# Two row tiles between the layers moved beside the gate, and an output projection in pieces of 256 columns

### What is the reference?

```python
def bit_linear(x, w, b, dim_in):
    x_norm = simple_rms_norm(x, dim_in)      # x / rms * dim**-0.5
    x_q = activation_quant(x_norm)           # clip(round(x * 127 / max|x|)) * max|x| / 127, by row
    w_q = jnp.sign(w) * jnp.mean(jnp.abs(w))
    return jnp.einsum('bsd,od->bso', x_q, w_q) + b

xn = _layernorm(x)
# recurrent branch: hs from a scan over time, y = sum_n hs * C
gate = sigmoid(xn @ Wg + bg)
y_full = (y + xn * Dp) * gate
s = y_full @ Wo                              # output projection, 2048 x 2048
# feed-forward branch
h = bit_linear(xn, w1, b1, 2048)             # 2048 -> 8192
h = gelu(h)
g = silu(bit_linear(h, w2, b2, 8192))        # 8192 -> 2048
out = x + s * g
```

### What does the change do?

During the 16 gate steps VectorE and ScalarE also work on rows: after each gate step VectorE takes two row steps (`ROW_DVE`) and ScalarE those up to `ROW_ACT`, so that tiles 0 and 1 are finished and tile 2 is scaled and through GELU when the gate ends. TensorE turns the two tiles in the middle or at the end of gate steps 7, 8, 13, 14 and 15. The sigmoid is written back in place in PSUM, so that gate step c waits for `yf_done` of step c - 2 and not for the sigmoid, and the spread uses one pair of banks instead of two. The total for the first layer's scale is formed behind gate step 0. The load of `b1B` is split into four parts that alternate with the parts of tile 0's load. The output projection works in eight pieces of 256 columns with four buffers (pieces 2 to 7 share two of them); its 32 groups now stand among tiles 2 to 5. Four `k2c` buffers are used for the first two tiles, three after that. Some small tensors change place.

```diff
+    ROW_DVE = [0] + [2 * c for c in range(1, 16)]
+    ROW_ACT = [0, 1, 3, 6, 8, 8, 10, 14, 18, 20, 22, 24, 24, 28, 32, 36]
+    TURN_MID = {7: (0, 0), 8: (0, 2), 14: (1, 1), 15: (1, 3)}
+    TURN_END = {7: (0, 1), 8: (0, 3), 13: (1, 0), 14: (1, 2)}
+    def wo_ahead(t):
+        return {2: range(0, 5), 3: range(7, 14), 4: range(16, 23), 5: range(25, 32)}.get(t, range(0))
+    def wo_between(t, j):
+        return {(2, 0): 5, (2, 2): 6, (3, 0): 14, (3, 2): 15, (4, 0): 23, (4, 2): 24}.get((t, j))
...
-        k2c = [sb(f"k2c{i}", (134 + 2 * i) * KB, 1024, BF16) for i in range(2)]
-        WoB = [sb("WoB0", 142 * KB, 16 * 512, BF16), sb("WoB1", 190 * KB, 16 * 512, BF16)]
+        k2c = [sb(f"k2c{i}", (134 + 2 * i) * KB, 1024, BF16) for i in range(4)]
+        WoB = [sb(f"WoB{i}", at * KB, 16 * 256, BF16) for i, at in enumerate((142, 150, 190, 198))]
...
-            e.dma_start(out=b1B[:], in_=b1B_hbm).then_inc(b1_in, 16)
             for t in range(8):
                 for c in range(4):
-                    if t >= 1:
+                    if t == 0:
+                        e.dma_start(out=b1B[:, c * 2048:(c + 1) * 2048],
+                                    in_=b1B_hbm[:, c * 2048:(c + 1) * 2048]).then_inc(row_in[c], 16)
+                    else:
                         e.wait_ge(q2_done, 8 * (t - 1) + 2 * c + 2)
...
# ScalarE
+            for c in range(16):
+                e.wait_ge(pg_done, c + 1)
+                e.activation(out=gate_banks(c), in_=gate_banks(c), func=AF.Sigmoid, bias=bgc[:, c:c + 1]).then_inc(gt_done, 1)
+                for j in range(ROW_ACT[c - 1] if c else 0, ROW_ACT[c]):
+                    row_step(j)
...
# VectorE
+            for c in range(16):
+                e.wait_ge(pyb_done, c + 1)
+                if c >= 1:
+                    e.wait_ge(yf_done, c)
+                e.scalar_tensor_tensor(out=sf[:], in0=xnT_ow[:, c * TOWN:(c + 1) * TOWN], scalar=Dpc[:, c:c + 1],
+                                       in1=spread_banks(), op0=ALU.mult, op1=ALU.add).then_inc(sf_done, 1)
+                e.wait_ge(sf_done, c + 1)
+                e.wait_ge(gt_done, c + 1)
+                e.tensor_mul(yfB[:, c * TOWN:(c + 1) * TOWN], sf[:], gate_banks(c)).then_inc(yf_done, 1)
...
+                for j in range(ROW_DVE[c - 1] if c else 0, ROW_DVE[c]):
+                    row_step(j)
+            for j in range(ROW_DVE[15], 13 * 8):
+                row_step(j)
...
# TensorE, gate(c)
-                    e.wait_ge(gt_done, c - 1)
+                    e.wait_ge(yf_done, c - 1)
...
+                    if k == 7 and c in TURN_MID:
+                        turn_rows(*TURN_MID[c])
...
-                    e.wait_ge(sf_done, c - 1)
+                    e.wait_ge(sf_done, c)
...
# TensorE, wo_group(u): four groups for each piece p = u // 4
-                for k in range(16):
-                    m = e.matmul(wo_bank(u), yfB[:, k * TOWN + t * 128:k * TOWN + (t + 1) * 128],
-                                 WoB[db % 2][:, k * 512:(k + 1) * 512], start=(k == 0), stop=(k == 15))
+                for h in range(2):
+                    t = 2 * (u % 4) + h
+                    for k in range(16):
+                        m = e.matmul(wo_bank(u)[:, h * 256:(h + 1) * 256], yfB[:, k * TOWN + t * 128:k * TOWN + (t + 1) * 128],
+                                     wo_place(p)[:, k * 256:(k + 1) * 256], start=(k == 0), stop=(k == 15))
...
+            for t in range(2, 8):
+                for u in wo_ahead(t):
                     wo_group(u)
+                for j in range(4):
+                    turn_rows(t, j)
+                    if wo_between(t, j) is not None:
+                        wo_group(wo_between(t, j))
...
# GpSimd, the issues of the projection's weights
+            def wo_load(p):
+                if p >= 4:
+                    e.wait_ge(wo_done, 4 * (p - 1))
+                if p >= 2:
+                    e.wait_ge(wo_in[p % 2], 16 * (p // 2))
```

More of the change, by code:

```diff
@@ L158, in build_program @@
         a1col = sb("a1col", 1664, 24, F32)
[L159 to L165, removed]
+        alphas = sb("alphas", 1760, 4, F32)
+        aw1 = sb("aw1", 206 * KB, 128, F32)
+        onesf = sb("onesf", 206 * KB + 512, 128, F32)
+        hs = sb("hs", 207 * KB + 512, 24, F32)
+        maskc = sb("maskc_t", 207 * KB + 608, 1, F32)
+        pexp = sb("pexp", 207 * KB + 640, 2, F32)
+        bnb = sb("bnb", 207 * KB + 672, 24, F32)
         etmp = sb("etmp", 4 * KB, 512, F32)
@@ L327, in w1_ready, with wo_place, k2c_place @@
             return w1_in[i % 3], 16 * (i // 3 + 1)
-        def wo_of(t):
-            return range((0, 10, 18, 25, 32)[min(t, 4)], (10, 18, 25, 32, 32)[min(t, 4)])
+        def wo_place(p):
+            return WoB[p] if p < 2 else WoB[2 + p % 2]
         def wo_bank(u):
             return bank((0, 1, 2, 3, 6, 7)[u % 6])
+        def k2c_place(n):
+            return k2c[n % 4] if n < 16 else k2c[n % 3]
         def by_chunks(dst, i, half):
@@ L579, in wo_evict @@
                 e.wait_ge(sev_done, u + 1)
-                e.dma_start(out=s_hbm[u], in_=sev[u % 3][:]).then_inc(s_out[u % 3], 16)
-            for t in range(8):
-                us = list(wo_of(t))
+                p, t = u // 4, 2 * (u % 4)
+                e.dma_start(out=s_hbm[8 * (p // 2) + t:8 * (p // 2) + t + 2, :, 256 * (p % 2):256 * (p % 2) + 256
+                                      ].rearrange("t p c -> p t c"),
+                            in_=sev[u % 3].rearrange("p (t c) -> p t c", t=2)).then_inc(s_out[u % 3], 16)
@@ new lines, in gelu, with square @@
+            def gelu(t, c):
+                rc = row[:, c * 2048:(c + 1) * 2048]
+                e.wait_ge(z_done, 4 * t + c + 1)
+                e.activation(out=rc, in_=rc, func=AF.Gelu).then_inc(ge_done, 1)
+            def square(t, c):
+                n = 4 * t + c
+                e.wait_ge(ge_done, n + 1)
+                if n >= 1:
+                    e.wait_ge(sq2_done, n)
+                if c == 0 and t >= 1:
+                    e.wait_ge(hst, 6 * t)
+                if c == 0 and t >= 2:
+                    e.wait_ge(tp_done, 8 * t)
+                e.activation(out=k2T[t][:, 0:2048] if t < 2 else sqd[:], in_=row[:, c * 2048:(c + 1) * 2048],
+                             func=AF.Square, accum_out=hs[:, c:c + 1]).then_inc(sq2_done, 1)
@@ new lines, in evict_k2, with row_step @@
+            def evict_k2(t, p):
+                n = 8 * t + p
+                if p == 0 and t == 4:
+                    e.wait_ge(wo_done, 8)
+                if p == 0 and t == 5:
+                    e.wait_ge(wo_done, 32)
+                e.wait_ge(tp_done, n + 1)
+                e.activation(out=k2T[t][:, p * 1024:(p + 1) * 1024], in_=bank_bf(4 + n % 2), func=AF.Copy).then_inc(tev_done, 1)
+            def row_step(j):
+                t, i = j // 16, j % 16
+                if i < 4:
+                    gelu(t, i)
+                elif i < 8:
+                    square(t, i - 4)
+                else:
+                    evict_k2(t, i - 8)
@@ L588, in _ @@
-                    e.activation(out=rc, in_=rc, func=AF.Gelu).then_inc(ge_done, 1)
+                    if t > 2:
+                        gelu(t, c)
+                    for u in WO_GELU.get((t, c), ()):
+                        wo_evict(u)
                 for c in range(4):
[L590 to L599, removed]
+                    square(t, c)
                 if t == 7:
@@ L603, in _ @@
                         e.activation(out=sg2[q][:], in_=w2f[q][:], func=AF.Sign).then_inc(sgn2, 1)
-                for u in us:
+                for u in WO_SQUARE.get(t, ()):
                     wo_evict(u)
@@ L617, in _ @@
                 for p in range(8):
-                    n = 8 * t + p
-                    e.wait_ge(tp_done, n + 1)
-                    e.activation(out=k2T[t][:, p * 1024:(p + 1) * 1024], in_=bank_bf(4 + n % 2), func=AF.Copy).then_inc(tev_done, 1)
+                    evict_k2(t, p)
+                    for u in WO_TURN.get((t, p), ()):
+                        wo_evict(u)
             def silu(v):
@@ L815, in _, with z_step, largest, row_factors @@
             e.tensor_sub(yhl[32:64], pm[32:64, 3072:4096], yhl[32:64]).then_inc(ylo_set, 1)
[L816 to L840, removed]
+            def z_step(t, c):
+                rc = row[:, c * 2048:(c + 1) * 2048]
+                e.wait_ge(row_in[c], 16 * (t + 2))
+                e.scalar_tensor_tensor(out=rc, in0=rc, scalar=a1col[:, t:t + 1], in1=b1B[:, c * 2048:(c + 1) * 2048],
+                                       op0=ALU.mult, op1=ALU.add).then_inc(z_done, 1)
+            def largest(t, c):
+                e.wait_ge(ge_done, 4 * t + c + 1)
+                e.reduce_max(out=hs[:, 4 + c:5 + c], in_=row[:, c * 2048:(c + 1) * 2048], axis=AX.X,
+                             apply_absolute_value=True).then_inc(mx_done, 1)
+            def row_factors(t):
                 e.wait_ge(mx_done, 4 * t + 4)
@@ L857, in _, with rounding @@
```

(89 more changed lines are left out.)

66 lines of the change are left out of this document (25 added, 41 removed).

### Where does the old version spend its time?

One profiled execution on the slowest core, in us unless ns is written; L12 is line 12 of the kernel. 1 busy time (PEld: TensorE's weight loads), 2 busy tenths in 40 slices (PEclk: granted clock), 3 DMA queues, 4 the chain that ended last, 5 costly groups with the idle time before them and its releaser, 6 DMA issues.

```text
span 1612.1 us, 18995 instructions; the slowest of 8 cores (1600.7 to 1612.1 us)
## 1 busy us (share of the span) xinstructions
PE 1349.7 (84%) x6466; PEld 603.1 (37%) x6466; DVE 998.2 (62%) x886; ACT 844.8 (52%) x736; POOL 66.4 (4%) x108
## 2 busy tenths in 40 slices
PE   3799899999999999997997792216999999999816
PEld 1344444433333333343443442113444444444302
DVE  7753565389999999632366688887335546412335
ACT  5643555189999999411155678887223233223231
POOL 1110000000000000000000000000001000020000
PEclk9999999999999999999999895557999999999958
DMA  9977668255555655595268554445447667659998
GB/s 307 328 224 205 211 216 261 71 181 195 203 189 201 201 187 180 131 248 91 40 126 193 171 170 172 160 133 187 165 155 287 230 220 283 232 166 286 307 277 232
DMA packets 97022, 323.33 MB, mean 201 GB/s; under 512 B 9488, under 2 KB 17680, under 8 KB 74080
## 3 DMA queue, kind: packets, MB, share of 16 engines
q1 hardware_dynamic: 56064, 224.41, 42.4%
q0 software_dynamic: 17024, 55.65, 14.4%
q10 hardware_dynamic: 23840, 42.07, 7.0%
HBM read 283.56 MB, written 56.62 MB: 211 GB/s over the span
## 4 chain that ended last, share of the span: by engine, by line
PE 51%; DMA 16%; issue 13%; DVE 11%; ACT 7%; SPq 1%; ACTq 1%; POOL 0%; DVEq 0%; POOLq 0%
PE pm L1103 21%; PE pm L943 11%; PE pm L1027 6%; DMA zb<-S2sc 6%; DVE d L768 4%; PE pm L1076 4%; PE pm L1012 3%; DMA row<-S1sc 3%; PE pm L990 2%; DMA w1f<-w1blk 1%; DMA WgB<-Wg 1%; PE pm L1091 1%; ACT k2T L598 1%; DVE d L776 1%; DVE ev L668 1%
## 5 line engine op out<-in xcount | busy, mean ns | idle before, releaser
L1103 PE MATMUL pm<-sg,k2T 128*128 128x512 bf16 x2048 | 447.3, 382 | 42.2 <-ACT sg L635 40.9
L943 PE MATMUL pm<-sl,k1T 128*128 128x512 bf16 x2048 | 463.9, 383 | 20.7 <-ACT k1T L495 20.7
L1103 PEld LDWEIGHTS pm<-sg,k2T 128*128 128x128 bf16 x2048 | 201.2, 98 | 288.0 <-issue 49.8
L943 PEld LDWEIGHTS pm<-sl,k1T 128*128 128x128 bf16 x2048 | 195.1, 98 | 286.6 <-issue 70.0
L635 ACT ACTIVATE sg<-w2f 128x2048 bf16<-128x2048 f32 x62 | 118.3, 1908 | 235.4 <-PE pm L1103 218.2
L878 DVE TENSOR_REDUCE aw<-w2f 128x1 f32<-128x2048 f32 x64 | 145.6, 2284 | 139.1 <-DMA w2f<-w2blk 139.1
L1091 PE MATMUL pm<-eyeb_t,k2c 128*128 128x128 bf16 x512 | 52.3, 275 | 126.2 <-DVE k2c L870 100.4
L442 ACT ACTIVATE sl<-w1f 128x2048 bf16<-128x2048 f32 x64 | 121.6, 1900 | 14.5 <-DMA w1f<-w1blk 9.0
L1076 PE MATMUL pm<-WoB,yfB 128*128 128x512 bf16 x512 | 117.0, 392 | 8.3 <-ACT sev L578 7.6
L1027 PE MATMUL pm<-xnT_ow,WgB 128*128 128x512 bf16 x512 | 114.6, 382 | 8.2 <-DMA WgB<-Wg 8.2
L661 DVE TENSOR_REDUCE aw<-w1f 128x1 f32<-128x2048 f32 x48 | 108.8, 2266 | 0.1
(11 more groups left out here) (108 smaller groups left out, 1256.2 us busy)
## 6 DMA issues: line engine op xcount, KB each, us to landing
w1f<-w1blk SPq DMA_DIRECT2D x80, 1024.0 KB, 6.6
w2f<-w2blk SPq DMA_DIRECT2D x64, 1024.0 KB, 6.0
S1sc<-ev ACTq DMA_DIRECT2D x128, 256.0 KB, 3.9
row<-S1sc SPq DMA_DIRECT2D x32, 1024.0 KB, 7.9
w2f<-w2blk POOLq DMA_DIRECT2D x16, 1024.0 KB, 10.4
xt<-x_sh POOLq DMA_DIRECT2D x8, 1024.0 KB, 7.6
WgB<-Wg POOLq DMA_DIRECT2D x16, 512.0 KB, 6.3
WoB<-Wo POOLq DMA_DIRECT2D x4, 2048.0 KB, 24.0
```

The costliest lines, as they stand in the source:

```text
L943: m = e.matmul(bank(n % 4), k1T[:, k * TOWN + t * 128:k * TOWN + (t + 1) * 128], sl_of(ib)[:, k * 512:(k + 1) * 512], start=(k == 0), stop ...
L1103: m = e.matmul(bank(t), k2T[t][:, ic * 128:(ic + 1) * 128], sg2[q % 4][:, c * 512:(c + 1) * 512], start=(ic == 0), stop=(ic == 63))
```

### How fast was the old version?

| what | value |
| --- | --- |
| time, median of 3 | 1619.66 us (1615.98 to 1620.71) |
| profiled execution, its own time | 1613.67 us |
| its span on the slowest core (core 5) | 1612.1 us |
| spans of the 8 cores | 1600.7 to 1612.1 us |
| granted TensorE clock, mean by core | 0.926 to 0.930 |
| TensorE matmul busy | 1349.7 us, 84% |
| VectorE busy | 998.2 us, 62% |
| ScalarE busy | 844.8 us, 52% |
| first gate matmul starts | 673.3 us |
| last gate step's `yfB` starts | 805.35 us |
| second product's stage starts | about 1109 us |

### What did the forecast say?

Between gate and second product the row chain on VectorE and ScalarE, not TensorE, set the pace; the second product would start near 820 + 195 + 24 = 1039 us, not 1109, saving 70: 1549 us, 1526 to 1578 in 8 of 10 cases.

### Faster or slower?

New time over old: 0.9643, so faster.

The changed kernel takes 1562.33 us (median of 4 runs: 1556.84, 1557.74, 1566.91 and 1643.09). Before, the median is 1620.18 us. The ratio is 0.9643, 95% interval 0.9591 to 0.9695: 3.6% faster, some 58 us. The profiled execution took 1556.84 us, its span is 1555.3 us.

A forecast was written before the change was run, and what follows sets the result against it.

The forecast's parts named there:

- The mechanism of the gain: Between gate and second product: two tiles and the third's scaling move into VectorE's 86.9 us idle in the gate; 70 us saved.
- the price of the output projection: Tiles 2 to 5: projection, 117.0 us on TensorE, no longer hidden; TensorE some 16 us over row chain, narrower pieces perhaps 8.
- forecast 15 us longer: Gate: moved row work, 128 transposes and row loads beside the gate weights add 15 us, so it ends near 820 us.
- two row steps a gate step: Gate: moved row work near 5 us a step; with the gate operations VectorE needs about 7.9 us, TensorE 7.5.
- forecast 195 us and 24 us on top: Behind the gate: tile 2 about 25 us, five tiles of 34 us, together 195; 24 more until the second product near 1039.
- some 16 us over the row chain: Tiles 2 to 5: projection and half of the transposes (26 us) make TensorE set the pace, some 16 us over the chain.
- The 8 us: Projection behind the gate: narrower pieces with their weight loads and smaller transfers add perhaps 8 us.
- Behind the second product's start: From the second product on: what follows is unchanged.
- The forecast's strongest way to a slower kernel: Gate becomes a chain over one spread bank, 12 us a step, projection pieces late; about 1630 us; slower had chance 0.04.
- The other rival: Projection, forecast of a follow-up: smaller pieces start it and free buffers earlier, bringing part of the gain; under 1610 us.

### Why was the prediction right, and which term was too small?

The forecast was 1549 us, 1526 to 1578; the kernel took 1562.3 us, 13 us above the likeliest case and inside the range. The mechanism of the gain was right. What the forecast had too small was the price of the output projection on the tiles left behind the gate, and its reason for that price was wrong. In what follows the stage is the time from the end of the gate to the start of the second product.

**The main cause.** The kernel became 58 us faster because two row tiles, and the scaling and GELU of a third, run on VectorE and ScalarE while TensorE computes the gate, where VectorE had been idle 86.9 us. With that overlap taken out and all else of the change kept, the kernel took 1628.9 us, 0.7% more than the kernel before; with it, 1562.3 us. In the mean of the 8 cores the second product started at 1107.5 us before, at 1113.1 us with the overlap taken out, and at 1048.2 us in the changed kernel. So the overlap is worth 64.9 us there, and the rest of the change costs about 5.6 us.

**The gate, forecast 15 us longer, ending near 820 us.** Right: on the profiled core its end moved from 806.6 to 818.3 us, and by 13.3 us in the mean of the cores; with the overlap taken out 3.6 us of these were still there. The forecast reckoned with two row steps a gate step and with transposes. Its figures for one step are off by a few tenths, and neither enters the sum: near 5 us and 2.5 us make 7.5 and not 7.9 for VectorE, and 114.6 and 9.6 us over 16 steps make 7.8 and not 7.5 for TensorE. Measured, VectorE was busy 103.9 us in the 16 steps, 6.5 us a step. Of the 12 us the turning on TensorE takes 8.5, and its products 2 (126.2 us against 124.2). Its waits are nearly as long as before, but for something else. In the program the scaling of tile 0's fourth piece stands ahead of the gate's `sf`: VectorE waited 8.3 us for that piece, `sf` ran at 720.1 us though its spread had been there since 704.2, and TensorE stood 9.5 us. The kernel before lost 8.2 us near the same place, waiting for gate weights; a stall changed its owner.

**ScalarE in the gate.** The forecast did not see that sigmoid and GELU take turns. The trace has 12 table loads of 1283 ns in the gate, against one before; 15.4 us on ScalarE, which is busy 79.6 us of 145. Of it little reaches the path, as far as the waits show: VectorE waited 3.8 us in all for a sigmoid, 0.7 before. The Trainium skill, "ScalarE: Activation LUTs", section "What ACT_TABLE_LOAD costs", states about 1283 ns for the load and about 1380 ns of draining for each switch to another set; on the load the trace agrees, the draining has no row of its own here.

**The tiles left, forecast 195 us and 24 us on top.** Here lies the error, 13.7 us. The stage took 232.7 us on the profiled core (818.3 to 1051.0 us), not 219. The step that failed is "TensorE therefore sets the pace there, some 16 us over the row chain, and the narrower pieces ... add perhaps 8 us". The 8 us had no row behind them. The whole term measured 37.7 us (232.7 - 195) instead of 24: tile 2 took 28 us for a forecast 25, tiles 3 to 5 took 136.2 us for 102, and tiles 6 and 7 together came within a microsecond of their 68. Its reason was wrong as well: TensorE did not set the pace. With half of the projection's products left out, which took 49 us of work from TensorE (70.0 us of products against 119.3), the stage became 2 us shorter, and TensorE waited 22.1 us for projection weights instead of 9.2.

What stood in its place can be read from VectorE's waits, in us, number and longest. First tiles 3 to 5 of the changed kernel (846.25 to 982.42 us, 136.2 us), then the same tiles of the kernel before, of which only tile 3 had projection groups among it (939.36 to 1040.51 us, 101.2 us):

```profile
DVE row L872 <- DMA row<-S1sc: 20.8, 8, 6.4
DVE hs L885 <- ACT sqd L617: 16.5, 3, 6.3
DVE k2c L913 <- PE pm L1125: 5.8, 6, 2.5
DVE k2c L913 <- ACT row L668: 3.1, 1, 3.1
...
DVE k2c L870 <- PE pm L1091: 5.5, 12, 1.3
DVE hs L845 <- ACT k2T L598: 3.7, 3, 1.2
DVE row L835 <- DMA row<-S1sc: 3.5, 5, 1.4
```

VectorE's own work is nearly the same (84.1 and 83.2 us). Of the 35 us that the three tiles became longer, 17.3 are waits for row pieces, 12.8 waits for ScalarE's squares, 3.1 a wait for ScalarE's part of the rounding, and 0.3 waits for TensorE's turning. The squares come late because the change moved the evictions too: in the kernel before all evictions of a tile stand behind its squares in ScalarE's program, and in the changed kernel four of them stand among the GELUs of each of the tiles 3, 4 and 5.

A wait in a trace is inferred, so each of the two large ones was also taken away, in a kernel of its own. Without the loads of the last four pieces, VectorE's waits for row pieces in the stage fell from 20.6 to 8.0 us (means of the 8 cores), those for squares rose from 21.0 to 24.1, and the stage was 9.6 us shorter. With twelve of ScalarE's evictions on VectorE, the waits for squares fell to 10.5 us, those for row pieces stayed (19.5), and the stage was only 4.6 us shorter: the twelve cost VectorE 8.2 us of work of its own. With half of the products, no loads and the moved evictions together it was 20.5 us shorter, more than the 16.3 us of the three alone. So late row pieces and, somewhat less, late squares are the two causes of the excess; how they act on each other was not separated.

**Transfers in tile 5.** The longest of the waits for row pieces can be followed in the trace of the changed kernel. GpSimd issues the loads of the projection's pieces and computes the power of each tile, in one order:

```profile
891.49 1.19 POOL L1264 DMA_DIRECT2D WoB<-Wo x1 [17.21 <-PE pm L1167]
915.20 0.56 POOL L1272 TENSOR_TENSOR hs<-hs,pexp 128x1 f32<-128x1 f32 x1 [22.52 <-DVE hs L887]
916.66 2.17 POOL L1264 DMA_DIRECT2D WoB<-Wo x1 [0.89 <-issue]
925.99 1.39 POOL L1264 DMA_DIRECT2D WoB<-Wo x1 [7.16 <-PE pm L1167]
```

Piece 6 needs groups 16 to 19 to be done. TensorE had them at 905.5 us:

```profile
891.36 14.14 PE L1167 MATMUL pm<-WoB,yfB 128*128 128x256 bf16 x128
```

but the load stands behind the power of tile 4 and went out at 916.66 us, with piece 7 at 925.99 and tile 5's four row pieces between 920.0 and 928.6 us. The DMA engines' busy tenths in 40 slices of 905 to 950 us:

```profile
DMA  7600000003540599999999999999999999999873
```

They stood idle from 907 to 915 us and were then at nine tenths or more from 921 to 947 us; the row pieces took 18.5 us to land in the median, where the median of all is 8.0 us. VectorE waited for all four, 14.2 us together, of which 6.4 us, for the first, lie ahead of the tile's first scaling and so in tile 4's time. The Trainium skill, "Trainium Kernel Development and Optimization", section "Key Constraints", says that transfers issued from the queues of different engines run on the same 16 DMA engines and interleave; the trace agrees, with 18.5 us against 8.0. That the missing loads shortened tile 4 from 47.1 to 40.4 us and tile 5 from 47.6 to 42.6 us supports this; issuing the piece ahead of the power was not tried, so its share stays argued.

**The clock.** Tiles 6 and 7 run at a granted clock of 0.50 of full speed, that is the lower level of 1.2 GHz, with TensorE busy 7.9 us of 32. The last tiles before had the same (0.50 in tile 6, TensorE busy 9.9 us of 36), and it was rightly left out of the sum.

**Behind the second product's start** nothing was forecast to change. From its first to its last matmul, mean of the cores, it took 485.4 us before and 488.3 us after, which is 3 us of the 59 given back (1107.5 - 1048.2 = 59.3).

**The rivals.** The forecast's strongest way to a slower kernel, a gate whose 16 steps take 12 us each, did not come. From one `sf` to the next the steps took 7.0 to 9.3 us, but for the two in which VectorE waited for tile 0's row pieces: these took 13.1 and 17.9 us. The other rival, that the pieces of 256 columns bring the gain, is refuted: put alone into the kernel before they took 1630.3 us in the one execution that can be compared as a whole, and over all executions its dies that can be compared were on average 0.9% slower than those of the kernel before. The narrow matmuls kept TensorE as busy as the wide ones (1024 of 256 columns 119.3 us, 512 of 512 columns 117.0).

### What carries over to other kernels?

Work for engines that are idle beside a stage bound by TensorE can be worth nearly its whole length: here the overlap took 74.6 us from the stage behind the gate and made the gate 9.7 us longer. But the length of what remains must be read again. A chain over several engines and the transfers need not run at the pace of the busiest one: taking 49 us of work from TensorE gave 2 us. Compare the waits of the engine that carries the chain with those of a stretch that is not held up; here that names the causes of nearly the whole excess. Where an engine's program both issues loads and takes part in a chain, look at which load stands behind which result, and where other work, here the evictions, stands ahead of a link of the chain.

### What did the runs show that was not expected?

- Leaving out half of the products of a stage in which TensorE was busy 136 of 164 us (818 to 982 us, 26.3 + 37.7 + 36.0 + 36.1) moved its end by 2.3 us. A busy share near 0.83 did not make it the pace-setter.
- In the kernel before two tiles with 25 us of projection matmuls each took 34.6 and 35.3 us, one to three us more than the tiles without any (32.7 to 33.4 us). In the changed kernel tiles with the projection took 41.5 to 47.6 us.
- The table loads of ScalarE, 12 of 1283 ns, show in VectorE's waits with 3 us at most (3.8 us for sigmoids against 0.7). No run was made without them.
- A projection piece of 1024 KB landed after 10.6 to 25.2 us (median 17.1), the wide pieces of 2048 KB after 13.9 to 27.6 us (median 24.0), both on core 5. Half the size did not land in half the time. Both kernels had other transfers under way beside them.
